# Graph block with a routed feed-forward part: four expert slots share a pass through the first layer, both products in float32r halves

## The chip, the cores and the metric

The kernel runs on one core of a Trainium2 chip. The metric is the device time of one execution in microseconds, the median of three runs.

## What is computed

For 6250 nodes of 256 features the block adds a relational graph layer and a linear attention to x, and then a routed feed-forward part. Only the last one is touched by what follows:

```python
# xf: layer norm of the sum so far, (6250, 256); E = 8 experts, hidden width 1024
H = gelu(xf @ W1 + b1, approximate=False)
probs = softmax(H @ Wg + bg)
assign = argmax(probs)
for e in range(8):
    y = H @ Wd[e] + bd[e]
    out = out + where(assign == e, probs[:, e:e+1] * y, 0.0)
return x + out
```

## The kernel before

The program is a row of stages, each a block of its own on all engines; a stage starts when the one before it has ended everywhere. `edges` and `relations` (to about 750 us) build a table of messages, `moments` and `readout` (to about 3007 us) do the attention and sum the gathered edges, and three stages do the feed-forward part:

- `gate` (lines 1105 to 1295, 3010 to 3354 us): seven batches of seven tiles of 128 nodes. SyncE loads x1 (line 1151), VectorE and ScalarE normalise, TensorE transposes, multiplies by W1 (line 1280) and by Wg (line 1269). x and its norm go to `rows` in device memory. Beside this GpSimd's queue loads Wd and bd (lines 1165 and 1167), 8 MB and 1 MB, at its start.
- `choose` (lines 1298 to 1442, to about 3443 us): softmax and argmax on VectorE, each node's place in a list sorted by expert, and 49 indirect DMAs of GpSimd that scatter node number and probability into `order` (line 1361). Each batch of seven scatters first copies its indices and entries (lines 1355, 1356). The lists are cut into SLOTS = 56 slots of 128 nodes, each with one expert.
- `experts` (lines 1445 to 1580): one slot after another. SyncE reads the slot's list into om (line 1484) once the slot four before it is finished. GpSimd turns the node numbers to integers (line 1493), gathers the rows into xs (line 1496) two slots ahead, and stores res by an indirect DMA (line 1505). TensorE transposes the rows (line 1556), multiplies by W1 in float32 (line 1567; eight chunks of 128 hidden units, two halves of the 256 inputs), ScalarE applies gelu (line 1522), TensorE multiplies by the expert's Wd (line 1575), VectorE adds the bias (line 1540) and scales and adds x (line 1544). A float32 product is two passes in the trace. The transposes of slot t+1 stand in TensorE's order between the first layer and the projection of slot t. The expert's number is read into a register on VectorE (line 1537) and TensorE (line 1560).

`after(engine, semaphore, value)` is a wait that falls away when the value isn't positive. `keep` holds buffers that outlive a stage. `relations` uses float32r already: its matrices are split into a rounded high part and the rest (lines 344, 350, 398), and three products of the halves (line 437) replace one in float32.

Of the kernel before, what the change touches and what calls it, by code (L numbers as in the profile page):

```python
# [21 lines left out]
ALU = mybir.AluOpType  # L22
# [6 lines left out]
P = 128  # L29
# [244 lines left out]
def relations(nc, keep, x, table):  # L274
# [3 lines left out]
    with Scope(nc) as s:  # L278
        xs = s.sb("r_x", [P, 2, C])
        sq = s.sb("r_sq", [P, C])  # L280
# [51 lines left out]
        def _(act):  # L332
            def square(n, k):
                act.wait_ge(xc_ready, n)
                nc.scalar.activation(sq[:], xs[:, k, :], ACT.Square).then_inc(squared, 1)
# [31 lines left out]
        def _(v):  # L367
# [7 lines left out]
            def normalise(n, k):  # L375
                v.wait_ge(squared, n)
                step(nc.vector.tensor_reduce(var[:], sq[:], AX_X, ALU.add))
# [69 lines left out]
class Gather:  # L447
# [4 lines left out]
    def __init__(self, nc, s, keep, table, first, per, tag, counted=0):  # L452
# [8 lines left out]
        self.where_ready, self.pool_go = s.sem("where_ready"), s.sem("pool_go")  # L461
# [639 lines left out]
DEEP, LEAD = 4, 2  # L1101
assert SLOTS % DEEP == 0


def gate(nc, keep, x1, rows, Wd, W1, b1, Wg, bg, bd, order):


    with Scope(nc) as s:
# [50 lines left out]
        def _(pool):  # L1159
# [138 lines left out]
def choose(nc, keep, order):  # L1298
# [3 lines left out]
    with Scope(nc) as s:  # L1302
# [9 lines left out]
        slot = s.sb("c_slot", [P, 2, LB], I32)  # L1312
        entry = s.sb("c_entry", [P, TILES, 2])
        held = s.sb("c_held", [P, 2, LB, 2])
# [8 lines left out]
        consts, exps, sel_ready, counted, placed, slot_ready, pool_go, steps, shifted = (s.sem(n) for n in (  # L1323
            "consts", "exps", "sel_ready", "counted", "placed", "slot_ready", "pool_go", "dve_steps", "shifted"))
        scattered = s.sems("scattered", 2)
        block = s.block()
        batches = TILES // LB
        n_consts = 8

        @block.gpsimd  # L1330
        def _(pool):
# [32 lines left out]
            for k in range(2):  # L1364
                pool.wait_ge(scattered[k], 16 * LB * (batches // 2 + 1 - k))
# [298 lines left out]
```

## Time and profile before

| | |
|---|---|
| median of three runs | 3880.79 us (3876.03 to 3885.76) |
| the profiled execution | 3882.18 us, its span 3880.5 us |
| TensorE busy (products / weight loads) | 3385.4 us, 87% / 2825.5 us |
| VectorE, ScalarE, GpSimd busy | 1781.5, 794.6, 1924.2 us |
| mean granted clock of TensorE | 0.905 of 2.4 GHz |
| gate, choose, experts | 3010 to 3354, 3354 to 3443, 3451 to 3880 us |

The clock is given as a share of full speed: 1.00 is 2.4 GHz and 0.50 is 1.2 GHz. Times within the profile are microseconds from the start of the span, unless marked ns. PE is TensorE, PEld its weight loads, DVE VectorE, ACT ScalarE, POOL GpSimd, SP SyncE; a q behind a name is the engine's instruction queue. In square brackets stands how long the engine sat idle before a piece and what released it; busy time of PE is modelled from pipelined products and doesn't mean full rate, so distances between starts are the better measure of it.

### The profile page before, as it was taken

Reading aid. Unit: us, or ns where it says so; the run is one execution under the profiler, and the core shown is the slowest. Engines: PE = TensorE matmul, PEld = TensorE weight load, DVE = VectorE, ACT = ScalarE, POOL = GpSimd, SP = SyncE. Lnnn points to the kernel's source line nnn. Section 1 sums busy time; section 2 is a strip of 40 time slices with the busy share of each in tenths; the row PEclk is TensorE's granted clock in tenths of the full one; section 3 lists DMA queues with packets and bytes.
Section 4 is the critical chain, followed back from the end, with each engine's and each line's share of the span. In section 5 each row is a group of like instructions: output and inputs, shape, how many; then the busy total and the mean of one; then the engine's idle time right before and its main releaser. Section 6 shows DMA issues by size and latency. Waiting matters only on the chain. (4 is left out here: it accounts for less than half of the span.)

```text
span 3880.5 us, 63162 instructions
## 1 busy us (share of the span) xinstructions
PE 3385.4 (87%) x21285; PEld 2825.5 (73%) x21286; DVE 1781.5 (46%) x3941; ACT 794.6 (20%) x1877; POOL 1924.2 (50%) x1887
## 2 busy tenths in 40 slices
PE   4999999778888888799999999999998499639998
PEld 3888888545555555698989898988988366439998
DVE  5444444467666666544544454544543333201111
ACT  2222222100000000122222222222221133113332
POOL 0000000167777777577777777777776000143232
PEclk8999999889888898788989989889898699769999
DMA  3444444423333333233333333333333511001111
GB/s 134 199 198 196 198 199 199 187 76 96 97 96 97 97 96 98 70 106 99 103 101 101 104 101 104 99 100 103 100 103 87 181 57 57 20 20 54 54 52 39
DMA packets 140549, 415.42 MB, mean 107 GB/s; under 512 B 41794, under 2 KB 66874, under 8 KB 134098
## 3 DMA queue, kind: packets, MB, share of 16 engines
q0 software_dynamic: 88752, 243.07, 21.7%
q1 hardware_dynamic: 51746, 171.74, 11.2%
q8 instruction: 24, 0.39, 0.0%
q14 instruction: 27, 0.22, 0.0%
HBM read 260.04 MB, written 155.57 MB: 107 GB/s over the span
## 5 line engine op out<-in xcount | busy, mean ns | idle before, releaser
L493 POOL DMA_INDIRECT g_queries_rows<-table,k_idxT x980 | 1089.0, 1111 | 325.4 <-issue 288.3
L493 POOL DMA_INDIRECT g_keys_rows<-table,k_idxT x588 | 615.9, 1047 | 252.3 <-issue 171.2
L522 PE MATMUL g_queries_sum<-g_queries_hot,g_queries_rows 128*128 128x64 f32 x3920 | 507.7, 286 | 94.6 <-DMA g_queries_rows<-table,k_idxT 84.5
L522 PEld LDWEIGHTS g_queries_sum<-g_queries_hot,g_queries_rows 128*128 128x128 f32 x3920 | 488.3, 203 | 108.8 <-issue 102.0
L437 PE MATMUL r_acc<-r_w_high,r_xT 128*128 128x512 f32 x1960 | 538.2, 393 | 11.4 <-DVE r_xT L390 11.4
L816 ACT COPY q_fT<-q_turned 128x512 f32<-128x512 f32 x441 | 255.7, 587 | 978.4 <-PE q_turned L925 978.3
L937 PE MATMUL q_y<-k_mom,q_fT 128*128 128x66 f32 x3136 | 435.7, 285 | 0.0
L437 PEld LDWEIGHTS r_acc<-r_w_high,r_xT 128*128 128x128 f32 x1960 | 365.3, 188 | 85.8 <-issue 11.7
L937 PEld LDWEIGHTS q_y<-k_mom,q_fT 128*128 128x128 f32 x3136 | 410.4, 204 | 17.0 <-issue 17.0
L522 PEld LDWEIGHTS g_keys_sum<-g_keys_hot,g_keys_rows 128*128 128x128 f32 x2352 | 303.7, 209 | 152.9 <-issue 135.5
L522 PE MATMUL g_keys_sum<-g_keys_hot,g_keys_rows 128*128 128x64 f32 x2352 | 323.1, 296 | 101.5 <-DMA g_keys_rows<-table,k_idxT 76.6
L318 POOL DMA_DIRECT2D r_x<-in_x_dram x48 | 26.0, 542 | 656.0 <-PE r_turned L422 617.9
L307 DVE COPY k_aggT<-r_acc 128x512 f32<-128x512 f32 x245 | 169.1, 690 | 321.3 <-PE r_acc L437 321.3
L437 PE MATMUL r_acc<-r_w_low,r_xT 128*128 128x512 f32 x980 | 303.1, 390 | 0.0
L553 DVE TENSOR_TENSOR m_kk<-m_kd 128x1024 f32<-128x1024 f32 x196 | 239.8, 1223 | 64.7 <-PE m_acc L714 58.4
L925 PE MATMUL q_turned<-k_ident,q_qq 128*128 128x128 f32 x1568 | 260.4, 300 | 5.3 <-DVE q_qq L553 4.9
L553 DVE TENSOR_TENSOR q_qq<-q_qd 128x1024 f32<-128x1024 f32 x196 | 239.5, 1223 | 48.4 <-PE q_turned L925 42.1
L712 PE MATMUL m_acc<-m_kk,m_v 128*33 128x512 f32 (+1 forms) x784 | 245.6, 710 | 5.2 <-DVE m_kr L560 5.2
L307 ACT COPY k_aggT<-r_acc 128x512 f32<-128x512 f32 x245 | 143.9, 587 | 507.7 <-PE r_acc L437 507.7
L925 PEld LDWEIGHTS q_turned<-k_ident,q_qq 128*128 128x128 f32 x1568 | 216.3, 168 | 20.3 <-DVE q_qq L553 5.7
L531 DVE TENSOR_TENSOR k_aggT<-k_aggT,g_queries_sum 128x128 f32 x245 | 70.1, 286 | 346.9 <-PE g_queries_sum L522 346.9
L1567 PEld LDWEIGHTS f_hp<-f_xT,k_w 128*128 128x128 f32 x1792 | 210.9, 193 | 3.8 <-DVE f_xT L1532 1.0
(243 smaller groups left out, 3974.1 us busy)
## 6 DMA issues: line engine op xcount, KB each, us to landing
table<-k_aggT SPq DMA_DIRECT2D x49, 2560.0 KB, 7.5
g_queries_rows<-table,k_idxT POOLq DMA_INDIRECT x980
rows<-n_both SPq DMA_DIRECT2D x7, 1792.0 KB, 6.4
g_keys_rows<-table,k_idxT POOLq DMA_INDIRECT x588
k_wd<-in_L_ffn_Wd_dram POOLq DMA_DIRECT2D x8, 1024.0 KB, 19.5
x<-q_res SPq DMA_DIRECT2D x49, 128.0 KB, 2.0
n_both<-x SPq DMA_DIRECT2D x7, 896.0 KB, 5.1
r_x<-in_x_dram POOLq DMA_DIRECT2D x48, 128.0 KB, 2.3
```

Source lines behind the costliest of these rows:

```text
L307: copy(rows[:, k, c * 512:(c + 1) * 512], acc[:, c % BANKS, :]).then_inc(emptied[c % 2], 1)
L318: pool.dma_start(xs[:, k, :], x[bass.ds((n - 1) * P, P), :]).then_inc(loaded[k], 16)
L437: last = nc.tensor.matmul(acc[:, c % BANKS, :], xT[:, k, a, kc, :], w[:, kc, c * RPC:(c + 1) * RPC, :].rearrange("p r o -> p (r o)"), star ...
L493: self.nc.gpsimd.indirect_dma_start(self.rows[:, j, t, :], None, self.table, bass.IndirectOffsetOnAxis(ap=self.keep.idxT[:, col:col + 1], ...
L522: last = self.nc.tensor.matmul(self.sum[:, j % 2, k * WIN:(k + 1) * WIN], self.rows[:, j, t, k * P:(k + 1) * P], self.hot[:, j, t, :], sta ...
L531: self.nc.vector.tensor_tensor(self.keep.aggT[:, :, bass.ds(node, WIN)], self.keep.aggT[:, :, bass.ds(node, WIN)], self.sum[:, j % 2, 0:KC ...
L553: nc.vector.tensor_tensor(out[:, hp * n:(hp + 1) * n].rearrange("p (h s d) -> p h s d", s=SHIFTS, d=D), plain, shifted, ALU.mult).then_inc ...
L712: last = nc.tensor.matmul(acc[p0:p0 + DV, hp, :], v1[0:m, h, :], kk[0:m, h * n:(h + 1) * n], start=first, stop=is_last(i), skip_group_chec ...
L816: nc.scalar.copy(fT[:, b % RING], turned[:, b % 2]).then_inc(copied, 1)
L925: last = nc.tensor.transpose(turned[:, b % 2, n, :], a, keep.ident[:])
L937: last = nc.tensor.matmul(y[:, hp * DV2:(hp + 1) * DV2], fT[:, b % RING, n, :], m, start=False, stop=(b == FCH - 1), skip_group_check=True)
L1567: last = nc.tensor.matmul(hp[:, b, c, :], keep.w1[:, kc, n * P:(n + 1) * P], xT[:, kc, :], start=(kc == 0), stop=(kc == KC - 1))
```

## The change

The 56 slots go through `experts` in 14 rounds of four. The x of a round is transposed into one PSUM tile of 2 x 512 columns and split into a high half (ScalarE's rounding copy to float32r) and a low half (VectorE's subtraction). For each of the 8 chunks of hidden units, six float32r products 512 columns wide (high W1 by high x, low by high, high by low, two input halves) fill one PSUM bank; gelu works in place there, and its result is split into h_high and h_low, in a ring of three chunks. The projection of a chunk runs LAG = 2 chunks behind: per slot three float32r products with h as the stationary operand and 256 columns of the expert's Wd. VectorE's `finish(r - 1)` (bias, scale, add, for four slots) stands behind chunk 2 of round r; TensorE's `turn(r + 1)` stands behind the hidden products of chunk 3 of round r. om, node and xs hold eight slots, and the list of a slot is loaded when the slot eight before it is finished. GpSimd's order is: fetch round 0; then for each round fetch the next one and store this one. All loops are unrolled.

W1 and Wd are kept as high and low halves. They are loaded (Wd in eight parts through two buffers), rounded by ScalarE and subtracted by VectorE in `choose`, behind VectorE's own steps there; the loads stand on SyncE. The gate keeps a W1 of its own in float32. The loads of Wd and bd leave the gate. The scatters of `choose` read their indices and entries in place, on one semaphore. In `relations` the buffer for squares becomes a part of keep.logit, and some buffers and semaphores have another lifetime.

```diff
-        sq = s.sb("r_sq", [P, C])
+        sq = keep.logit[:].rearrange("p t e -> p (t e)")[:, 0:C]
...
-            for c in range(HC):
-                pool.dma_start(keep.wd[:, c].rearrange("p (e o) -> p e o", o=C),
-                               Wd[:, c * P:(c + 1) * P, :].rearrange("e p o -> p e o")).then_inc(keep.wd_loaded, 16)
-            pool.dma_start(keep.bd[:], bd.rearrange("e c -> (e c)").partition_broadcast(P)).then_inc(keep.wd_loaded, 16)
...
-            def scatter(i, k, use):
-                after(pool, scattered[k], 16 * LB * (use - 1))
-                pool.sem_inc(pool_go, 1)
-                nc.gpsimd.tensor_copy(slot[:, k], where[:, bass.ds((i - 1) * LB, LB)]).then_inc(slot_ready, 1)
-                nc.gpsimd.tensor_copy(held[:, k], entry[:, bass.ds((i - 1) * LB, LB), :]).then_inc(slot_ready, 1)
-                pool.wait_ge(slot_ready, 2 * i)
-                pool.sem_inc(pool_go, 1)
-                for t in range(LB):
-                    m = LAST if isinstance(i, int) and i == batches and t == LB - 1 else P
-                    nc.gpsimd.indirect_dma_start(order, bass.IndirectOffsetOnAxis(ap=slot[0:m, k, t:t + 1], axis=0),
-                                                 held[0:m, k, t, :], None).then_inc(scattered[k], 16)
-            pairs(pool, scatter, batches)
-            for k in range(2):
-                pool.wait_ge(scattered[k], 16 * LB * (batches // 2 + 1 - k))
+            for t in range(TILES):
+                m = LAST if t == TILES - 1 else P
+                nc.gpsimd.indirect_dma_start(order, bass.IndirectOffsetOnAxis(ap=where[0:m, t:t + 1], axis=0),
+                                             entry[0:m, t, :], None).then_inc(scattered, 16)
+            pool.wait_ge(scattered, 16 * TILES)
...
+        @block.sync
+        def _(sp):
+            sp.dma_start(w1[:], W1.rearrange("(k p) h -> p k h", p=P)).then_inc(w1_loaded, 16)
+            sp.dma_start(keep.bd[:], bd.rearrange("e c -> (e c)").partition_broadcast(P)).then_inc(bd_loaded, 16)
+            for c in range(HC):
+                after(sp, low_ready, c if c >= 2 else 0)
+                sp.dma_start(wd[:, c % 2].rearrange("p (e o) -> p e o", o=C),
+                             Wd[:, c * P:(c + 1) * P, :].rearrange("e p o -> p e o")).then_inc(wd_loaded[c % 2], 16)
+            sp.wait_ge(bd_loaded, 16)
         @block.scalar
         def _(act):
             act.wait_ge(shifted, 1)
             nc.scalar.activation(prob[:], logit[:], ACT.Exp).then_inc(exps, 1)
+            act.wait_ge(w1_loaded, 16)
+            nc.scalar.copy(keep.w1_high[:], w1[:]).then_inc(high_ready, 1)
+            for c in range(HC):
+                act.wait_ge(wd_loaded[c % 2], 16 * (c // 2 + 1))
+                nc.scalar.copy(keep.wd_high[:, c, :], wd[:, c % 2]).then_inc(high_ready, 1)
...
+            def low(n):
+                v.wait_ge(high_ready, n + 1)
+                if n == 0:
+                    nc.vector.tensor_tensor(keep.w1_low[:], w1[:], keep.w1_high[:].bitcast(F32),
+                                            ALU.subtract).then_inc(low_ready, 1)
+                else:
+                    nc.vector.tensor_tensor(keep.wd_low[:, n - 1, :], wd[:, (n - 1) % 2],
+                                            keep.wd_high[:, n - 1, :].bitcast(F32), ALU.subtract).then_inc(low_ready, 1)
...
+ROUND = 4
+ROUNDS = SLOTS // ROUND
+SLOT_RING = 2 * ROUND
+H_RING, LAG = 3, 2
...
+        xs = s.sb("f_xs", [P, SLOT_RING, 2 * C])
+        x_high, x_low = (s.sb(f"f_x_{n}", [P, 2, KC, ROUND * P], F32R) for n in ("high", "low"))
+        h_high, h_low = (s.sb(f"f_h_{n}", [P, H_RING, ROUND * P], F32R) for n in ("high", "low"))
+        res = s.sb("f_res", [P, ROUND, C])
+        turned = s.ps("f_turned", [P, KC, ROUND * P])
+        hp = s.ps("f_hp", [P, 2, ROUND * P])
+        y = s.ps("f_y", [P, 2, 2, 2, C])
...
+            for t in range(SLOTS):
+                after(sp, node_ready, t + 1 - SLOT_RING)
+                after(sp, res_ready, t + 1 - SLOT_RING)
+                off = sp.value_load(keep.offs[0:1, t:t + 1], min_val=0, max_val=EXP * REGION)
+                sp.dma_start(om[:, t % SLOT_RING, :], order[bass.ds(off, P), :]).then_inc(listed[t // ROUND % 2], 16)
+            def fetch(t):
+                k = t % SLOT_RING
+                pool.wait_ge(listed[t // ROUND % 2], 16 * ROUND * (t // SLOT_RING + 1))
+                after(pool, stored[t % ROUND], 16 * (t // ROUND - 1))
+                after(pool, res_ready, t + 1 - SLOT_RING)
                 pool.sem_inc(pool_go, 1)
                 nc.gpsimd.tensor_copy(node[:, k, :], om[:, k, 0:1]).then_inc(node_ready, 1)
+                pool.wait_ge(node_ready, t + 1)
                 pool.sem_inc(pool_go, 1)
                 nc.gpsimd.indirect_dma_start(xs[:, k, :], None, rows_flat,
+                                             bass.IndirectOffsetOnAxis(ap=node[:, k, :], axis=0)).then_inc(gathered[t // ROUND % 2], 16)
+            def put(t):
+                pool.wait_ge(res_ready, t + 1)
+                nc.gpsimd.indirect_dma_start(out, bass.IndirectOffsetOnAxis(ap=node[:, t % SLOT_RING, :], axis=0),
+                                             res[:, t % ROUND, :], None, bounds_check=N - 1,
+                                             oob_is_err=False).then_inc(stored[t % ROUND], 16)
+            for j in range(ROUND):
+                fetch(j)
+            for r in range(ROUNDS):
+                if r + 1 < ROUNDS:
+                    for j in range(ROUND):
+                        fetch((r + 1) * ROUND + j)
+                for j in range(ROUND):
+                    put(r * ROUND + j)
...
+            def split(r):
+                act.wait_ge(turned_sem, r + 1)
+                after(act, h_summed, HC * (r - 1))
+                nc.scalar.copy(x_high[:, r % 2], turned[:]).then_inc(x_high_ready, 1)
+            split(0)
+            for m in range(steps):
+                r, c = m // HC, m % HC
+                act.wait_ge(h_summed, m + 1)
+                nc.scalar.activation(hp[:, m % 2, :], hp[:, m % 2, :], ACT.Gelu,
+                                     bias=keep.b1T[:, c:c + 1]).then_inc(h_ready, 1)
+                act.wait_ge(h_ready, m + 1)
+                after(act, y_ready, m + 1 - H_RING)
+                nc.scalar.copy(h_high[:, m % H_RING, :], hp[:, m % 2, :]).then_inc(h_high_ready, 1)
+                if c == 5 and r + 1 < ROUNDS:
+                    split(r + 1)
         @block.vector
+            def split(r):
+                v.wait_ge(x_high_ready, r + 1)
+                nc.vector.tensor_tensor(x_low[:, r % 2], turned[:], x_high[:, r % 2].bitcast(F32),
+                                        ALU.subtract).then_inc(x_low_ready, 1)
+            def finish(r):
+                v.wait_ge(y_ready, HC * (r + 1))
+                for j in range(ROUND):
+                    t = r * ROUND + j
+                    e = v.value_load(keep.which[0:1, t:t + 1], min_val=0, max_val=EXP - 1)
+                    nc.vector.tensor_tensor(product(r, j), product(r, j), keep.bd[:, bass.ds(e * C, C)],
+                                            ALU.add).then_inc(z_ready, 1)
+                    v.wait_ge(z_ready, t + 1)
+                    after(v, stored[j], 16 * r)
+                    v.wait_ge(gathered[r % 2], 16 * ROUND * (r // 2 + 1))
+                    nc.vector.scalar_tensor_tensor(out=res[:, j, :], in0=product(r, j),
+                                                   scalar=om[:, t % SLOT_RING, 1:2], in1=xs[:, t % SLOT_RING, C:2 * C],
+                                                   op0=ALU.mult, op1=ALU.add).then_inc(res_ready, 1)
+            split(0)
+            for m in range(steps):
+                r, c = m // HC, m % HC
+                v.wait_ge(h_high_ready, m + 1)
+                after(v, y_ready, m + 1 - H_RING)
+                nc.vector.tensor_tensor(h_low[:, m % H_RING, :], hp[:, m % 2, :], h_high[:, m % H_RING, :].bitcast(F32),
+                                        ALU.subtract).then_inc(h_low_ready, 1)
+                if c == 5 and r + 1 < ROUNDS:
+                    split(r + 1)
+                if c == LAG and r > 0:
+                    finish(r - 1)
+            finish(ROUNDS - 1)
         @block.tensor
+            def turn(r):
+                after(pe, x_low_ready, r)
+                pe.wait_ge(gathered[r % 2], 16 * ROUND * (r // 2 + 1))
+                for j in range(ROUND):
+                    k = (r * ROUND + j) % SLOT_RING
+                    for c in range(KC):
+                        last = nc.tensor.transpose(turned[:, c, j * P:(j + 1) * P], xs[:, k, c * P:(c + 1) * P],
+                                                   keep.ident[:])
                 last.then_inc(turned_sem, 1)
+            def hidden(m):
+                r, c = m // HC, m % HC
+                if c == 0:
+                    pe.wait_ge(x_high_ready, r + 1)
+                    pe.wait_ge(x_low_ready, r + 1)
+                after(pe, h_low_ready, m - 1)
+                products = [(w, a, kc) for w, a in ((keep.w1_high[:], x_high), (keep.w1_low[:], x_high),
+                                                    (keep.w1_high[:], x_low)) for kc in range(KC)]
+                for n, (w, a, kc) in enumerate(products):
+                    last = nc.tensor.matmul(hp[:, m % 2, :], w[:, kc, c * P:(c + 1) * P], a[:, r % 2, kc, :],
+                                            start=(n == 0), stop=(n == len(products) - 1))
+                last.then_inc(h_summed, 1)
+            def project(m, chosen):
+                r, c = m // HC, m % HC
+                if c == 0:
+                    after(pe, res_ready, ROUND * (r - 1))
+                pe.wait_ge(h_high_ready, m + 1)
+                pe.wait_ge(h_low_ready, m + 1)
+                for j in range(ROUND):
+                    high, low = (a[:, m % H_RING, j * P:(j + 1) * P] for a in (h_high, h_low))
+                    e = bass.ds(chosen[j] * C, C)
+                    for n, (a, w) in enumerate(((high, keep.wd_high[:, c, :]), (high, keep.wd_low[:, c, :]), (low, keep.wd_high[:, c, :]))):
+                        last = nc.tensor.matmul(product(r, j), a, w[:, e], start=(c == 0 and n == 0 and j % 2 == 0),
+                                                stop=(c == HC - 1 and n == 2), skip_group_check=True)
                 last.then_inc(y_ready, 1)
+            turn(0)
+            chosen = None
+            for m in range(steps + LAG):
+                if m < steps:
+                    hidden(m)
+                    if m % HC == 3 and m // HC + 1 < ROUNDS:
+                        turn(m // HC + 1)
+                if m >= LAG:
+                    if (m - LAG) % HC == 0:
+                        t = (m - LAG) // HC * ROUND
+                        chosen = [pe.value_load(keep.which[0:1, t + j:t + j + 1], min_val=0, max_val=EXP - 1)
+                                  for j in range(ROUND)]
+                    project(m - LAG, chosen)
...
+        keep.w1_high, keep.w1_low = (s.sb(f"k_w1_{n}", [P, KC, HID], F32R) for n in ("high", "low"))
+        keep.wd_high, keep.wd_low = (s.sb(f"k_wd_{n}", [P, HC, EXP * C], F32R) for n in ("high", "low"))
```

## Rows read from the trace of the kernel before

**Rows 1.** table of stages: us; busy PE, PEld, DVE, ACT, POOL; granted clock; DMA share, GB/s.
```profile
3455.00:3881.00 426.00, 408.52 (x2800) 384.68 (x2800) 74.73 (x168) 129.25 (x449) 121.72 (x167) 0.98 0.18 50
```

**Rows 2.** chain that ended last, second slot: start us, us, what.
```profile
3468.50 3.57 PE f_hp L1567 x32
3472.29 3.46 PE f_y L1575 x16
```

**Rows 3.** timeline, TensorE in the table stage (float32r).
```profile
501.13 1.07 PE L437 MATMUL r_acc<-r_w_high,r_xT 128*128 128x512 f32 x4
502.49 1.07 PE L437 MATMUL r_acc<-r_w_high,r_xT 128*128 128x512 f32 x4
```

**Rows 4.** timeline, weight loads in the key stage.
```profile
1000.03 1.86 PEld L522 LDWEIGHTS g_keys_sum<-g_keys_hot,g_keys_rows 128*128 128x128 f32 x16 [0.96 <-issue]
```

**Rows 5.** groups by form: busy us, mean ns of one, idle before.
```profile
L816 ACT COPY q_fT<-q_turned 128x512 f32<-128x512 f32 x441 | 255.7, 587 | 978.4 <-PE q_turned L925 978.3
L1188 ACT ACTIVATE n_h<-n_hp,k_b1T 128x448 f32<-128x448 f32 x112 | 70.6, 634 | 180.9 <-PE n_hp L1280 180.8
L631 DVE TENSOR_TENSOR m_kv<-m_proj,k_bias_qkv 128x512 f32<-128x512 f32 x49 | 33.9, 692 | 19.3 <-PE m_proj L701 19.3
L398 DVE TENSOR_TENSOR r_w_low<-k_aggT,r_w_high 128x1024 fp32r<-128x1024 f32 x10 | 11.4, 1217 | 0.0
L1540 DVE TENSOR_TENSOR f_z<-f_y,k_bd 128x256 f32<-128x256 f32 x56 | 23.8, 425 | 174.6 <-PE f_y L1575 174.6
```

**Rows 6.** line 1537, the load of the expert's number on VectorE's queue.
```profile
L1537 DVEq TENSOR_LOAD <-k_which x56: 300/304/327, 3465.1 to 3860.3; - x56
```

**Rows 7.** timeline, around the end of one slot.
```profile
3599.52 0.48 DVE L1544 SCALAR_TENSOR_TENSOR f_res<-f_z,f_om,f_xs 128x256 f32<-128x256 f32 x1
3600.84 0.34 SPq L1484 DMA_DIRECT2D f_om<-order  x1
3600.93 1.01 POOL L1505 DMA_INDIRECT out_dram<-f_res,f_node  x1 [4.24 <-DVE f_res L1544]
```

**Rows 8.** DMA issues: KB each, median us from issue to landing.
```profile
f_om<-order SPq DMA_DIRECT2D x56, 1.0 KB, 1.7
f_xs<-rows,f_node POOLq DMA_INDIRECT x56, 3.4
```

**Rows 9.** timeline, the start of the expert stage.
```profile
3451.16 3.68 SPq L1484 DMA_DIRECT2D f_om<-order  x4
3453.04 0.18 POOL L1493 CAST f_node<-f_om 128x1 int32<-128x1 f32 x1 [9.75 <-DMA f_om<-order]
3454.11 0.99 POOL L1496 DMA_INDIRECT f_xs<-rows,f_node  x1 [0.89 <-DMA f_om<-order]
3456.15 0.98 POOL L1496 DMA_INDIRECT f_xs<-rows,f_node  x1 [0.85 <-POOL f_node L1493]
3458.89 1.44 PE L1567 MATMUL f_hp<-f_xT,k_w 128*128 128x128 f32 x5 [0.59 <-DVE f_xT L1532]
```

**Rows 10.** table of short stretches, columns as in rows 1.
```profile
2992.00:2994.00 2.00, 0.00 (x0) 0.00 (x0) 0.00 (x0) 0.00 (x0) 0.00 (x0) 1.00 1.08 101
2996.00:2998.00 2.00, 2.00 (x12) 2.00 (x11) 0.00 (x0) 0.00 (x0) 0.00 (x0) 0.50 0.00 0
3460.00:3462.00 2.00, 2.00 (x11) 2.00 (x11) 0.00 (x0) 0.00 (x0) 0.00 (x0) 0.50 0.32 113
3464.00:3466.00 2.00, 2.00 (x16) 1.87 (x15) 0.42 (x1) 1.99 (x9) 0.00 (x0) 1.00 0.00 0
```

**Rows 11.** timeline, the last store.
```profile
3868.72 0.98 POOL L1505 DMA_INDIRECT out_dram<-f_res,f_node  x1 [6.00 <-DVE f_res L1544]
```

**Rows 12.** line 1151, the loads of x1 in the gate.
```profile
DMA to landing us min/median/max: 5.0/5.1/31.4
```

**Rows 13.** timeline, GpSimd between two batches of scatters.
```profile
3383.07 0.97 POOL L1361 DMA_INDIRECT order<-c_held,c_slot  x1 [0.30 <-issue]
3385.18 0.98 POOL L1361 DMA_INDIRECT order<-c_held,c_slot  x1 [0.81 <-POOL c_held L1356]
```

More of the change, by code:

```diff
@@ L1100, with gate @@
 REGION = (TILES + 1) * P
-DEEP, LEAD = 4, 2
-assert SLOTS % DEEP == 0
-def gate(nc, keep, x1, rows, Wd, W1, b1, Wg, bg, bd, order):
+def gate(nc, keep, x1, rows, W1, b1, Wg, bg, order):
     with Scope(nc) as s:
@@ L1295, in _, with choose @@
             pairs(pe, body, batches)
-def choose(nc, keep, order):
+def choose(nc, keep, order, Wd, W1, bd):
     with Scope(nc) as s:
@@ L1434, in _ @@
             nc.vector.tensor_scalar(keep.offs[:], o2[:], float(EXP * REGION), None, ALU.min)
+            low(0)
+            for c in range(HC):
+                low(c + 1)
         @block.tensor
@@ L1442, in _ @@
             nc.tensor.matmul(counts[:, 0:TILES * EXP], keep.ones[:], flat, start=True, stop=True).then_inc(counted, 1)
+ROUND = 4
+ROUNDS = SLOTS // ROUND
+SLOT_RING = 2 * ROUND
+H_RING, LAG = 3, 2
+assert SLOTS % ROUND == 0
 def experts(nc, keep, rows, order, out):
     with Scope(nc) as s:
-        om = s.sb("f_om", [P, DEEP, 2])
-        node = s.sb("f_node", [P, DEEP, 1], I32)
-        xs = s.sb("f_xs", [P, DEEP, 2 * C])
-        xT = s.sb("f_xT", [P, KC, P])
-        h = s.sb("f_h", [P, HC, P])
@@ L1453, in experts @@
-        z = s.sb("f_z", [P, C])
-        res = s.sb("f_res", [P, DEEP, C])
-        turned = s.ps("f_turned", [P, 512])
-        hp = s.ps("f_hp", [P, 2, 4, P])
-        y = s.ps("f_y", [P, 2, 512])
-        listed, gathered, stored = (s.sems(n, DEEP) for n in ("listed", "gathered", "stored"))
-        node_ready, pool_go, turned_sem, xT_ready, h_summed, h_ready, y_ready, z_ready, res_ready = (s.sem(n) for n in (
-            "node_ready", "pool_go", "turned", "xT_ready", "h_summed", "h_ready", "y_ready", "z_ready", "res_ready"))
+        om = s.sb("f_om", [P, SLOT_RING, 2])
@@ new lines, in experts @@
+        node = s.sb("f_node", [P, SLOT_RING, 1], I32)
+        xs = s.sb("f_xs", [P, SLOT_RING, 2 * C])
[5 more added lines that the diff above has]
+        y = s.ps("f_y", [P, 2, 2, 2, C])
+        listed, gathered = s.sems("listed", 2), s.sems("gathered", 2)
@@ L1475, in ahead, with product @@
-        def ahead(t, k, i, n):
-            return t + n, (k + n) % DEEP, i + (k + n) // DEEP
+        steps = ROUNDS * HC
+        def product(r, j):
+            return y[:, r % 2, j // 2, j % 2, :]
         @block.sync
         def _(sp):
-            def body(t, k, i):
-                after(sp, res_ready, t - DEEP)
-                off = sp.value_load(keep.offs[0:1, bass.ds(t - 1, 1)], min_val=0, max_val=EXP * REGION)
-                sp.dma_start(om[:, k, :], order[bass.ds(off, P), :]).then_inc(listed[k], 16)
-            slots(sp, body)
+            for t in range(SLOTS):
[3 more added lines that the diff above has]
+                sp.dma_start(om[:, t % SLOT_RING, :], order[bass.ds(off, P), :]).then_inc(listed[t // ROUND % 2], 16)
@@ L1513, in _ @@
+            for j in range(ROUND):
[6 more added lines that the diff above has]
+                    put(r * ROUND + j)
+            for k in range(ROUND):
+                pool.wait_ge(stored[k], 16 * ROUNDS)
         @block.scalar
         def _(act):
[L1515 to L1523 removed]
```

170 lines of the change are left out of this document (48 added, 122 removed).

## The prediction

> **What bounds the kernel now.** I read the table of stages first, for the expert stage is the last one and nothing runs beside its end. TensorE is busy 408.5 of its 426 us [rows 1]. The chain of waits names only TensorE there: per slot 3.57 us of first layer (32 passes, 112 ns each), 3.46 us of projection (16 passes, 216 ns each) and 0.22 us of transposes between them, 7.25 us in all, with the same steps for each slot [rows 2]. Everything else (gelu, the lists, the gathers, the stores) lies beside it. Four slots cost 29.0 us: this is the number that a round of the new code has to beat. Then I looked for what the other engines take for one slot, since the change regroups them: ScalarE, VectorE and the two DMA queues have room, but each of their steps has a latency that the present order hides by working one or two slots ahead.
>
> **TensorE's work in a round of four.** The nearest rows for a float32r product are those of the table stage: groups of six products 512 wide start 1.36 us apart, 227 ns each [rows 3]. The hidden layer takes six such products per chunk: 1.36 us. The projection takes 12 products of 256 columns per chunk (4 slots x 3). No row shows that width in float32r. Bounds: half of 227 below, 113 ns; above, a weight load that doesn't overlap. A load and a product 64 wide follow each other every 111 ns (16 loads in 1.86 us, the last one 0.19) [rows 4], so a load costs at most that and hides beside a product; if it didn't, a product would take about 111 + 113 = 224 ns. I take 120 ns, so 1.44 us per chunk (ends 1.35 and 2.7). Eight transposes at 0.11 are 0.9 us. A round is 8 x 1.36 + 8 x 1.44 + 0.9 = 23.3 us against 29.0. If TensorE alone set the time, the stage would shrink by 14 x 5.7 = 80 us. The Trainium skill ("TensorE: Matmul & The Clock Gate", LDWEIGHTS) puts a load at 107 ns for 128 columns. By that, laid end to end with the product, a chunk of projection would take 2.6 us; the 111 ns per load and product together speak against it.
>
> **ScalarE and VectorE in a round.** Per chunk ScalarE does a gelu of 512 columns (448 take 634 ns, so about 0.70) and a copy of 512 (587 ns), VectorE one subtraction of 512 out of PSUM (692 ns); the split of x adds about 1.1 and 1.2 us per round [rows 5]. That is some 12 us on ScalarE and 11 on VectorE with the four finishing pairs (425 and about 480 ns [rows 5, 6]): neither is the bound. A chunk's h is ready 2.3 us after its last product (0.16 + 0.70 + 0.59 + 0.69 and three semaphore steps), and the next but one hidden chunk starts 4.2 us after it: no wait.
>
> **The new wait.** Here I follow one buffer, xs, which holds two rounds (SLOT_RING = 8), and the three places that handle it. TensorE transposes round r+2 right after chunk 3 of round r+1. VectorE finishes round r (and frees its slots of om, node and xs) after chunk 2 of round r+1, since `finish(r - 1)` stands at c == LAG. SyncE loads the list of a slot of round r+2 only once the slot eight before it is finished, and GpSimd's program has fetch(r+2) behind put(r). So the whole fetch of a round starts when chunk 2 ends, and TensorE asks for it one chunk later; the projection behind the transposes is blocked with it. From the end of hidden chunk 2:
> - 2.3 us until VectorE has h_low of chunk 2;
> - four finishing pairs. One pair is 0.95 us; the load of the expert's number on VectorE's queue (0.30 us and register steps, 0.7 in all) is hidden only behind the second instruction of the pair before [rows 6]: 1.18 us per slot, 4.6 us for four;
> - SyncE issues the last list 0.84 us after res (3600.00 to 3600.84), the four stores of GpSimd start 0.93 us after each res and lie beside it [rows 7]. The list lands in 1.7 us [rows 8] and GpSimd picks it up at 1.88 (3451.16 to 3453.04) [rows 9]: 2.7 us;
> - cast to gather 1.07 us, and fetches follow each other every 2.04 us (3454.11, 3456.15) [rows 9]: the fourth gather is issued 1.07 + 3 x 2.04 = 7.2 us later;
> - it lands in 3.4 us [rows 8], 3.5 with TensorE's wake-up.
>
> Together 20.3 us, of which TensorE covers 2.8 (one projection, one hidden chunk). It stands still for 17.5 us in each of the 12 rounds from turn(2) to turn(13); turn(1) was fetched at the start. What is queued behind the waiting transposes: seven projection chunks and the hidden chunks 4 to 7; who waits for them: all that follows, as y of this round is what frees the next slots. So it is a closed loop and not a hiccup.
>
> **The clock in it.** TensorE stands still in 2992 to 2994 at a granted clock of 1.00, and in 2996 to 2998, busy again, it has 0.50 (1.2 GHz). After the idle stage of choosing it starts its products at 3458.89 [rows 9], is at 0.50 in 3460 to 3462 and back at 1.00 (2.4 GHz) in 3464 to 3466 [rows 10]. A wait of 17.5 us is longer than the gap at 2992, so each round begins at 1.2 GHz, for some 5.5 us of work if it goes as at 3458.89, which costs 2.7 us. The Trainium skill ("TensorE: Matmul & The Clock Gate", HAM oscillation) has this as a rule: a DMA wait per tile makes every tile start cold. By that rule the price is paid 12 times, 32 us, and the trace agrees on both edges; without it the sum would be 32 us lower.
>
> **The loop's period** is 20.3 plus TensorE's part from the transposes to the end of the next chunk 2: 0.9 + 7 x 1.44 + 7 x 1.36 + 2.7 = 23.2 us. 43.5 us, against 29.0 now. The four loads of experts' numbers on TensorE's queue (about 2.6 us) come after chunk 2, where TensorE has 17.5 us to spare, and cost nothing.
>
> **The expert stage, laid out** (from the first list on):
> - start: four lists 1.11 us apart, 5.1 us to GpSimd's first cast, 7.2 to the fourth gather, 3.5 landing, transposes cold and the two splits 4.9 us: 20.8 us to the first product (before: 7.7 us, 3451.2 to 3458.9 [rows 9]);
> - to the end of chunk 2 of round 1: about 34 us (cold start, a pause for the first gelu with its table load, 11 hidden and 8 projection chunks);
> - 11 periods: 478.5;
> - wait for turn(13): 20.3;
> - the rest of TensorE's work: 0.9 + 12 x 1.36 + 15 x 1.44 + 2.7 = 41.5;
> - the last finish 4.8, 0.9 to the last store, and from there 11.8 us to the end as now (3868.72 to 3880.5) [rows 11].
>
> Sum 612.6 us against 429.3 now (3451.2 to 3880.5): +183.3.
>
> **The rest of the change.** Wd and bd no longer load at the start of the gate. There the first x1 load lands after 31.4 us, the median one after 5.1 [rows 12], and the whole chain of the first batch waits for it. With 2.4 MB in front of and beside it instead of 11.7 MB I expect a landing after about 8: -23 us (ends -19 and -26). Moved to SyncE at the start of choosing, w1, bd and two parts of wd are there before VectorE is free, which is some 5 us after the first scatter (what is left for it then works on one partition). From there each part costs a load, a copy (1.9 us) and a subtraction (2.3, twice 1217 ns less its fixed part [rows 5]), two in flight: about 11 us per pair, so some 40 us with the last six parts. The scatters cover them: 48 of them at 1.27 us are 61 us [rows 13]. A lower end below nothing has no reason here; above, were each load as slow as the first x1 load beside everything else (31 us), three pairs would take over 100 us and the stage would end some 45 us late. I take nothing, since only these loads run then. The scatters themselves lose the copies between batches: 2.11 us from start to start there instead of 1.27 (3383.07 to 3385.18) [rows 13], six times, and about as much at the start: -6 us. The aliased sq buffer and the semaphores cost nothing: the same instructions on another address, in a stage bound by TensorE.
>
> **Sum.** +183 - 23 - 6 = +154 on a span of 3880.5: 4034.5, and with the 1.7 us that this run has beyond its span, 4036. The profiled run is 1.4 us above the median of three, so I predict 4035.
>
> **Rivals.** (a) The fetch runs ahead after all and TensorE is the bound (something in my order of the queues is wrong). Then the 12 waits of 17.5 and their 2.7 us of clock are gone: 4035 - 242 = 3793. For it: the fetch of round 1 does run ahead. Against it: the code of all three queues, and no row that shortens the 11 us of GpSimd and landing. It decides from a fetch that starts more than 17 us sooner. Chance 0.05. (b) The weight load of a 256-wide float32r product isn't hidden: 224 instead of 120 ns. Of 112 chunks at 1.25 us more, a few lie beside the wait: about +130, 4165. Against: the 111 and 227 ns rows. Chance 0.07. (c) The clock stays at 1.2 GHz through the busy part of every round, because only half of each period is busy: 12 x 17.8 more, about 4250. Against: both returns to 1.00 came within 6 us of work. Chance 0.04. (d) Both a shorter chain (expert's numbers loaded early, quicker gathers, 3 us per round) and a full gate gain: 3995. Inside the forecast's own range.
>
> **How the numbers follow.** The loop repeats 12 times, so an error of 3 us in its period is 36 us; with the ends of the projection (113 ns) and of the gate and loads the forecast's own range is 3985 to 4105, chance 0.84, and it leaves out (a), (b) and (c). A measurement of this kernel tells 0.3% from no change. Faster 0.05, same 0.01, slower 0.94.
>
> **What would show it.** Stage table of the new kernel: expert stage 600 us long, TensorE busy about half of it, granted clock clearly under 0.98. TensorE's idle time ahead of f_turned, put down to the DMA of f_xs, near 12 x 17.5 us; POOL waits for the DMA of f_om once per round; transposes 43 to 44 us apart. The product of 256 columns at about 120 ns. The gate's first x1 load at 8 us, its stage about 23 us shorter. Wrong if transposes come every 23 us, if TensorE waits elsewhere in the round (for f_h), or if SyncE's first expert list isn't near 3422 (3451 less the 29 us of the two gains).

## The result, and the profile after

The changed kernel takes 4051.2 us (median of four, 4046.9 to 4055.1), the kernel before 3879.9 (3876.0 to 3885.8): 1.044 times as long [1.0422, 1.0458]. The forecast was 4035, range 3985 to 4105. The profiled execution has a span of 4053.5 us against 3880.5: 173.0 more. Each stage is measured between the starts of the same instructions in both traces.

| stage | before | after | difference | forecast |
|---|---|---|---|---|
| all ahead of the gate | 3010.7 | 3022.1 | +11.4 | 0 |
| gate (to the first constant of choosing) | 343.7 | 318.2 | -25.5 | -23 |
| choosing (to the first expert list) | 96.8 | 104.6 | +7.8 | -6 |
| experts (to the end) | 429.3 | 608.6 | +179.3 | +183.3 |

The first row is spread at least in part. In the eight profiles of the changed kernel and its variants, whose earlier stages are the same, the gate starts anywhere from 3016.8 to 3030.1 us. But in both profiles without the change it starts sooner, at 3010.7 and 3013.3. Whether the change has a part in the 11.4 us isn't shown.

The table of stages of the changed kernel, which answers to [rows 1] (us; busy PE, PEld, DVE, ACT, POOL; granted clock; DMA share, GB/s): gate, choosing, experts.

```profile
3022.00:3340.00 318.00, 294.36 (x1429) 202.46 (x1429) 102.41 (x105) 99.92 (x140) 1.61 (x2) 0.91 0.19 66
3340.00:3445.00 105.00, 2.98 (x4) 1.18 (x4) 38.54 (x57) 18.89 (x11) 63.68 (x57) 0.50 0.35 101
3445.00:4053.00 608.00, 361.86 (x2128) 322.16 (x2128) 144.62 (x238) 154.10 (x239) 120.89 (x168) 0.78 0.12 36
```

TensorE, busy 96% of the expert stage before, is busy 60% of it now (361.9 of 608 us), and the granted clock of the stage is 0.78 instead of 0.98. The table of waits says for what (engine, line, waited for: us in total, times, longest):

```profile
DVE f_h_low L1580 <- ACT f_h_high L1550: 412.8, 98, 21.3
ACT f_hp L1546 <- PE f_hp L1610: 408.9, 111, 23.2
POOL out_dram L1519 <- DVE f_res L1571: 400.3, 14, 34.6
PE f_turned L1596 <- DMA f_xs<-rows,f_node: 208.9, 12, 18.2
```

The last line is the one that matters: 12 waits ahead of the transposes, 17.4 us each. The longer waits of the other three engines run beside it, since all of them wait for TensorE in turn. The chain of work that ended last, one round of it:

```profile
3560.37 1.94 PE f_turned L1596 x8
3562.32 2.56 PE f_y L1624 x12
3564.88 1.54 PE f_hp L1610 x6
3566.42 1.42 PE f_y L1624 x12
3567.84 1.40 PE f_hp L1610 x6
...
3581.94 1.42 PE f_hp L1610 x6
3583.38 0.67 ACT f_hp L1546
3584.07 0.59 ACT f_h_high L1550
3584.69 0.33 DVE f_h_low L1580
...
3588.30 0.50 DVE f_res L1571
3588.87 0.42 SPq L1498
...
3591.03 1.75 DMA f_om<-order
```

and from there the timeline of GpSimd, with the last finish ahead of it and the next transposes behind:

```profile
3589.51 0.48 DVE L1571 SCALAR_TENSOR_TENSOR f_res<-f_y,f_om,f_xs 128x256 f32<-128x256 f32 x1
...
3592.95 0.18 POOL L1510 CAST f_node<-f_om 128x1 int32<-128x1 f32 x1 [0.78 <-DMA f_om<-order]
3594.31 1.00 POOL L1513 DMA_INDIRECT f_xs<-rows,f_node  x1 [1.17 <-issue]
...
3600.31 0.96 POOL L1513 DMA_INDIRECT f_xs<-rows,f_node  x1 [0.81 <-POOL f_node L1510]
```

Chunk 2 ends at 3583.36. 6.63 us later the fourth res is ready (3589.99). 2.96 later GpSimd starts the first of the four casts (3592.95), for which it waits until all four lists have landed. The fourth gather is issued 7.36 after that (3600.31), and the transposes start 3.39 later, at 3603.70. Together this is 20.3 us (20.4 as the mean of the twelve rounds), and 23.0 from the transposes to the end of chunk 2. The last eleven periods are 43.3 us on average, against 29.0 for four slots before.

### The profile page after: what moved, and what is told of

It is laid out like the page before. It is cut to its first block and busy times, and to the rows that moved or that the text cites. A ratio compares the mean times of both kernels' runs of the same rounds, so it can differ in the third digit from the quotient of the medians.

```text
span 4053.5 us, 61241 instructions
## 1 busy us (share of the span) xinstructions
PE 3343.0 (82%) x20613; PEld 2766.7 (68%) x20613; DVE 1872.8 (46%) x4020; ACT 836.2 (21%) x1676; POOL 1935.5 (48%) x1864
## 5 line engine op out<-in xcount | busy, mean ns | idle before, releaser
L437 PE MATMUL r_acc<-r_w_high,r_xT 128*128 128x512 f32 x1960 | 537.2, 393 | 11.4 <-DVE r_xT L390 11.4
L437 PEld LDWEIGHTS r_acc<-r_w_high,r_xT 128*128 128x128 f32 x1960 | 365.7, 189 | 85.3 <-issue 11.7
L1596 PE MATMUL f_turned<-k_ident,f_xs 128*128 128x128 f32 x112 | 26.3, 414 | 317.8 <-DMA f_xs<-rows,f_node 317.8
L1580 DVE TENSOR_TENSOR f_h_low<-f_hp,f_h_high 128x512 fp32r<-128x512 f32 x112 | 77.2, 690 | 412.8 <-ACT f_h_high L1550 412.8
L1519 POOL DMA_INDIRECT out_dram<-f_res,f_node x56 | 55.3, 988 | 413.3 <-DVE f_res L1571 400.3
```

What stands on the lines that cost most here:

```text
L437: last = nc.tensor.matmul(acc[:, c % BANKS, :], xT[:, k, a, kc, :], w[:, kc, c * RPC:(c + 1) * RPC, :].rearrange("p r o -> p (r o)"), star ...
L1580: nc.vector.tensor_tensor(h_low[:, m % H_RING, :], hp[:, m % 2, :], h_high[:, m % H_RING, :].bitcast(F32), ALU.subtract).then_inc(h_low_re ...
```

## The experiments

Each ratio compares a run with the kernel before, measured again beside it: 3882.4 us for late_turn, warm and lists, 3883.9 for open_loop and before_wd_late, 3887.5 for no_low and best. A period is the time from the transposes of one round to those of the next, averaged over the last eleven.

**late_turn: the transposes four chunks later.** The wait can be a fixed loop through the buffer, or something of the transposes themselves. If it is the loop, TensorE now has four more chunks of work (hidden layer and projection) to do while the fetch runs.

```diff
-                if c == 5 and r + 1 < ROUNDS:
+                if c == 7 and r + 1 < ROUNDS:
                     split(r + 1)
...
-                    if m % HC == 3 and m // HC + 1 < ROUNDS:
+                    if m % HC == 7 and m // HC + 1 < ROUNDS:
                         turn(m // HC + 1)
```

(The first pair of lines stands twice, for ScalarE and for VectorE.)

> The changed kernel with one thing moved: the transposes of the next round and the split behind them stand after chunk 7 and not after chunk 3. Theory (closed loop finish, list, fetch, transposes): TensorE now does four more chunks (4 x 2.8 = 11.3 us) while the fetch runs, so its wait falls from 17 us to about 6 per round; the split then lies on the path (about 1.2 us, and the clock is cold for part of it). Period of the transposes 31 to 33 us instead of 43.3, time about 3919 us. Rival 1 (TensorE is the bound, or waits for something in the round itself such as h): period stays at 43, time 4051. Rival 2 (the fetch is bound by its own transfers and not started late): the wait stays 17 us wherever it stands, time 4050 or more.

3919.6 us (3917.2 to 3922.0), 1.010 times the kernel before [1.0078, 1.0125]. The same line of the table of waits, 5.7 us each instead of 17.4:

```profile
PE f_turned L1596 <- DMA f_xs<-rows,f_node: 68.6, 12, 6.4
```

The period is 32.2 us. With three constants changed and no work removed, the loss falls from 171.3 to 37.2 us. From the end of chunk 2 to the transposes it is still 20.4 us on average, as in the changed kernel, though four chunks more lie between. So the fetch takes its time from the end of chunk 2, wherever TensorE asks for it: it is a closed loop that starts there.

**warm: what the clock costs.** 70 products without a use ahead of the wait keep TensorE busy in it.

```diff
                 after(pe, x_low_ready, r)
+                if r >= 2:
+                    for n in range(70):
+                        nc.tensor.matmul(turned[:, n % 2, :], keep.w1_high[:, 0, 0:P], x_high[:, (r - 1) % 2, 0, :],
+                                         start=True, stop=True)
```

> The changed kernel with 70 float32r products of 512 columns, whose results nobody reads, put ahead of the wait for the gathers in rounds 2 to 13 (they write the tile that the transposes overwrite): 15.9 us of work in a wait of 16.9. Theory (the clock falls in each wait and costs some 2.7 us of each round): granted clock near 1.00 in the expert stage, period 43.3 - 2.7 = 40.6, time about 4019 us. Rival (the clock costs nothing, as what it slows lies beside other work): 4051. If the products ran longer than the wait the time would be above 4051.

4026.8 us (4024.7 to 4039.7), ratio 1.0376 [1.0358, 1.0394]. The table of stages for 480 us of the loop shows a full clock:

```profile
3500.00:3980.00 480.00, 465.70 (x2533) 396.29 (x2531) 118.59 (x197) 122.50 (x191) 103.73 (x144) 0.99 0.14 40
```

The period falls from 43.3 to 41.8 only. From the first transpose to the first product of the next hidden chunk it is 4.17 us on average in the changed kernel and 2.34 here in nine rounds of twelve; the other three start with a part of it slow after all (3.09 to 3.93). The slow stretch reaches into that hidden chunk. The round of the chain above, in the changed kernel (columns as in the table of stages):

```profile
3560.00:3562.00 2.00, 1.63 (x9) 1.66 (x9) 0.00 (x0) 0.00 (x0) 0.00 (x0) 0.50 0.00 0
3562.00:3564.00 2.00, 2.00 (x11) 2.00 (x10) 0.00 (x0) 0.00 (x0) 0.00 (x0) 0.50 0.04 8
3564.00:3566.00 2.00, 2.00 (x10) 1.76 (x9) 0.00 (x0) 0.00 (x0) 0.00 (x0) 0.73 0.00 0
3566.00:3568.00 2.00, 2.00 (x16) 1.88 (x15) 0.23 (x1) 1.25 (x2) 0.00 (x0) 1.00 0.00 0
```

With the hidden chunk it is 5.86 us on average (5.06 to 6.45) against 3.74. The clock thus costs 2.1 us a round, some 25 in all, where I had 2.7 and 32; the run gets 1.5 of it back. Keeping the clock up leaves the loop as it is.

**lists: the lists and their casts a round early.** This takes one link out of the chain and leaves the gathers behind the stores.

```diff
-        om = s.sb("f_om", [P, SLOT_RING, 2])
+        om = s.sb("f_om", [P, SLOTS, 2])
...
-                after(sp, res_ready, t + 1 - SLOT_RING)
```

(node too has 56 entries; one cast serves a round and stands ahead of the stores of the round before.)

> The changed kernel with room for the lists and node numbers of all 56 slots: SyncE loads a round's lists once GpSimd has made the node numbers of two rounds before, and GpSimd makes a round's numbers with one copy a round early. The gathers still stand behind the stores of the finished round. Theory (every step between the last res and the last gather is in the loop): list load 2.7 us and three of the casts go, stores 1.27 us apart come in; from the last res to the landing 9.7 instead of 13.4 us, period 39.6, time about 4007 us. Rival (the list's load and the casts are hidden by the stores and the loop closes elsewhere): no change, 4051.

4010.5 us (4000.2 to 4013.5), ratio 1.0327 [1.0304, 1.035]; period 39.9, waits of 14.0 us. With the list and three of the casts out of the chain, and the stores in it, the loop is 3.4 us shorter, where 3.7 were expected. Most of it is elsewhere.

**open_loop: gathers ahead of the stores, too.** With lists' edits, the eight first gathers are issued at the start and those of round r + 2 ahead of the stores of round r; the finish follows chunk 1, the transposes chunk 6.

```diff
             for r in range(ROUNDS):
-                if r + 1 < ROUNDS:
+                if r + 2 < ROUNDS:
+                    nodes(r + 2)
                     for j in range(ROUND):
-                        fetch((r + 1) * ROUND + j)
+                        fetch((r + 2) * ROUND + j)
...
-                if c == LAG and r > 0:
+                if c == 1 and r > 0:
```

> The changed kernel with the loop opened: lists and node numbers of all slots as in the run with lists ahead; a round's gathers stand ahead of the stores of the round that frees their buffers; VectorE finishes a round after chunk 1 instead of 2; transposes and split stand after chunk 6 instead of 3. Counted from the end of hidden chunk 1: finished slots at 3.3 to 6.9 us, gathers issued 4.2 to 7.9, landed at 11.4; the transposes are asked for at 14.0. Theory (only the loop costs time, TensorE's work is 23.5 us per round): TensorE never waits for a gather after the first rounds, clock near 1.00, expert stage about 375 us instead of 609, time about 3817 us, 1.6% below the kernel before. Rival (something else of the change bounds the round once the wait is gone: the four loads of experts' numbers, the split of x, gelu in place): period 26 us or more, time 3850 or more.

3822.7 us (3814.8 to 3831.2), ratio 0.9836 [0.9816, 0.9856]: the same mathematics, and 1.6% less than the kernel before. The table of stages:

```profile
3500.00:3700.00 200.00, 198.46 (x1266) 177.02 (x1265) 83.26 (x138) 90.88 (x142) 68.34 (x77) 1.00 0.23 67
```

TensorE is the bound: no transposes after round 0 wait for a gather, the period is 24.1 us, and the expert stage is 381.2 us long instead of 429.3. This is the gain that lay in TensorE's work, which the order of the queues had turned into a loss: 14 x 4.9 = 69 us, less 14.8 for a later first product (22.5 us after the first list instead of 7.7) and 4.5 for a longer tail behind the last one. The run changes several places at once (room for the lists, the order on GpSimd, the finish, the transposes), so it doesn't say what each is worth.

**before_wd_late: the gate's gain by itself.** In the kernel before, GpSimd issues the loads of Wd only when the first x1 load has landed.

```diff
+            pool.wait_ge(x1_loaded, 16)
             for c in range(HC):
                 pool.dma_start(keep.wd[:, c].rearrange("p (e o) -> p e o", o=C),
```

> The kernel before, with one wait added: GpSimd starts the loads of Wd and bd in the gate once the first x1 load has landed. Theory (the first x1 load lands after 31.4 us because 9 MB of Wd and bd share the DMA engines with it): it lands after some 7 us, the gate is 24 us shorter, Wd is there long before the experts, time 3856 us. Rival (the small strided loads of Wg, b1 and bg ahead of it on SyncE's queue are what it waits for): no change, 3880 us.

3869.3 us (3866.9 to 3877.5), ratio 0.996 [0.9945, 0.9976]; the gate is 328.8 us long, 15 shorter rather than 25.5. The landing of the x1 loads (line 1151) and of the stores of rows (1153):

```profile
DMA to landing us min/median/max: 4.7/5.1/7.0
```

```profile
DMA to landing us min/median/max: 6.3/6.6/19.0
```

The first load is quick, but the store of the first batch now shares the queues with Wd, and the second x1 load stands behind it until 3058.04. The wait moved from one transfer to the next. The changed kernel, where these loads don't run in the stage at all, has the gain of 25.5 us: its x1 loads land in 4.6/4.9/7.2, the first one in 7.2 instead of 31.4.

**one_input and no_low: what slows the scatters.** Choosing became 7.8 us longer with fewer steps in it. The timeline of the changed kernel:

```profile
3363.85 0.96 POOL L1348 DMA_INDIRECT order<-c_entry,c_where  x1 [0.31 <-issue]
3364.36 2.27 DVE L1382 TENSOR_TENSOR k_w_low<-c_w,k_w_high 128x2048 fp32r<-128x2048 f32 x1
3365.12 6.75 POOL L1348 DMA_INDIRECT order<-c_entry,c_where  x1 [0.30 <-issue]
3366.56 4.47 DVE L1385 TENSOR_TENSOR k_wd_low<-c_wd,k_wd_high 128x2048 fp32r<-128x2048 f32 x2
3372.17 0.96 POOL L1348 DMA_INDIRECT order<-c_entry,c_where  x1 [0.30 <-issue]
```

One scatter takes 6.75 us instead of 0.96. It starts within the first of three subtractions and ends (3371.87) 0.84 us after the third (3371.03). In one_input, VectorE's subtraction for Wd has one input instead of two:

```diff
-                    nc.vector.tensor_tensor(keep.wd_low[:, n - 1, :], wd[:, (n - 1) % 2],
-                                            keep.wd_high[:, n - 1, :].bitcast(F32), ALU.subtract).then_inc(low_ready, 1)
+                    nc.vector.tensor_scalar(keep.wd_low[:, n - 1, :], wd[:, (n - 1) % 2], 0.0, None,
+                                            ALU.mult).then_inc(low_ready, 1)
```

> The changed kernel with VectorE's subtraction for the low half of Wd in the choosing stage replaced by a product with zero that reads one buffer instead of two; the low half of Wd is zero, so the third product of the projection adds nothing. Theory (GpSimd's scatters stand still while VectorE reads two buffers of SBUF): the scatters come 1.27 us apart throughout, 49 of them take 62 to 64 us instead of 77, and the whole 13 us less, 4038. Rival 1 (any long VectorE instruction, or the load of Wd itself, holds the scatters): 77 us and 4051 as before.

4051.0 us, one execution. Its timeline:

```profile
3366.90 2.27 DVE L1382 TENSOR_TENSOR k_w_low<-c_w,k_w_high 128x2048 fp32r<-128x2048 f32 x1
3367.67 4.62 POOL L1348 DMA_INDIRECT order<-c_entry,c_where  x1 [0.30 <-issue]
3369.11 2.34 DVE L1385 TENSOR_SCALAR k_wd_low<-c_wd 128x2048 fp32r<-128x2048 f32 x2
3372.59 0.96 POOL L1348 DMA_INDIRECT order<-c_entry,c_where  x1 [0.30 <-issue]
```

The form with one input lasts 1.17 us instead of 2.24, and this scatter again ends 0.84 us after the last of the three. Its first subtraction, for W1, still has two inputs, but later scatters stand beside a form with one input alone:

```profile
3389.00 1.26 DVE L1385 TENSOR_SCALAR k_wd_low<-c_wd 128x2048 fp32r<-128x2048 f32 x1 [6.74 <-ACT k_wd_high L1371]
3389.00 1.38 POOL L1348 DMA_INDIRECT order<-c_entry,c_where  x1 [0.30 <-issue]
...
3393.02 1.23 DVE L1385 TENSOR_SCALAR k_wd_low<-c_wd 128x2048 fp32r<-128x2048 f32 x1 [2.76 <-ACT k_wd_high L1371]
3393.20 1.87 POOL L1348 DMA_INDIRECT order<-c_entry,c_where  x1 [0.30 <-issue]
```

There are six of these, of 1.38 to 1.87 us; in the changed kernel the six behind the long one take 1.91 to 2.96. So my theory that two inputs are needed falls. From the first to the last scatter it is 69.1 us instead of 75.6. no_low leaves of VectorE's subtractions only eight columns a part; the low halves of W1 and Wd are left out, so the output is not the block's:

```diff
-                    nc.vector.tensor_tensor(keep.w1_low[:], w1[:], keep.w1_high[:].bitcast(F32),
+                    nc.vector.tensor_tensor(w1[:, 0, 0:8], w1[:, 0, 0:8], keep.w1_high[:, 0, 0:8].bitcast(F32),
                                             ALU.subtract).then_inc(low_ready, 1)
...
```

(The same for Wd, and the products that read the low weights read the high ones.)

> The changed kernel without the low halves of W1 and Wd: VectorE subtracts 8 columns of each part instead of 2048, and the products that would read the low weights read the high ones. Loads, ScalarE's copies and the number of products stay. The run with one input left open whether VectorE's work at all or the load of Wd stretches the scatters (69 us instead of 77, each long one ending with a VectorE instruction). Theory (any long VectorE instruction on SBUF holds GpSimd's scatter): the 49 scatters run 1.26 us apart from first to last, 62 to 63 us, lists start 15 us sooner after the start of choosing (90 instead of 105 us), time about 4036. Rival (the loads of Wd on the same DMA engines, or ScalarE's copies, stretch them): 70 us or more as with one input, time near 4045.

4045.1 us (4038.9 to 4051.2), ratio 1.0407 [1.0382, 1.0432]. The scatters (line 1348) of the changed kernel, then of no_low:

```profile
L1348 POOL DMA_INDIRECT order<-c_entry,c_where x49: 954/958/6754, 3359.5 to 3435.1; - x49
```

```profile
L1348 POOL DMA_INDIRECT order<-c_entry,c_where x49: 955/960/1560, 3368.6 to 3429.8; - x49
```

61.2 us from the first to the last, and the first list is 90.0 us behind the start of choosing instead of 104.6. The same loads and ScalarE's same copies run beside them, so it is VectorE's subtractions that cost the 14.6 us. The whole times of both runs say little, since their gates start 2.0 and 8.0 us later than that of the changed kernel.

**best: both cures.** open_loop, and the low halves made by TensorE (w and minus its high half, each times the identity, summed in PSUM) and copied out by ScalarE.

```diff
+                for q in range(4):
+                    after(pe, emptied, 4 * (n - 1) + q + 1)
+                    nc.tensor.matmul(rest[:, q, :], keep.ident[:], a[:, q * 512:(q + 1) * 512], start=True, stop=False)
+                    last = nc.tensor.matmul(rest[:, q, :], minus[:], high[:, q * 512:(q + 1) * 512],
+                                            start=False, stop=True)
```

> The kernel with the loop opened, and in the choosing stage the low halves on TensorE and ScalarE instead of VectorE: the identity times a part (float32) plus minus the identity times its high half (float32r) in PSUM, 4 x 512 columns per part, copied out by ScalarE. Theory: some 4.4 us of TensorE and 4.3 of ScalarE per part, nine parts done some 60 us after the start of the stage, before the scatters end; scatters undisturbed, 62 us instead of 77. Expert stage unchanged at 24.1 us per round. Time 3822.7 - 15 = 3808 us. Rival (TensorE at 1.2 GHz or ScalarE is slower than the scatters): the stage ends later than 90 us after its start and the gain is smaller or a loss.

3806.0 us (3802.8 to 3814.1), ratio 0.9794 [0.9778, 0.981]. Its first list comes 90.2 us after the start of choosing, 13.8 sooner than in open_loop, and the period is 24.2. The scatters:

```profile
L1351 POOL DMA_INDIRECT order<-c_entry,c_where x49: 955/962/1557, 3360.1 to 3421.3; - x49
```

## Why the prediction was right or wrong

- **The new wait: right.** "SyncE loads the list of a slot of round r+2 only once the slot eight before it is finished", and the wait it makes, 17.5 us forecast and 17.4 measured, 12 times. Its links, forecast and measured: to the fourth res 6.9 and 6.6, list 2.7 and 3.0, gathers 7.2 and 7.4, landing 3.5 and 3.4. The sum is 20.3 in both. late_turn and open_loop show the cause: with 11.3 us more of work beside the fetch the wait shrinks by 11.7, and with the chain cut it is gone.
- **TensorE's part: right in sum, by errors that cancel in part.** "Which costs 2.7 us" was too much: 2.1. Against it, groups of six products with the projection between them take 1.40 us, not 1.36, seven times. That the sum is so close (23.0 for 23.2) is in part luck. The product 256 wide, of which no row existed, comes every 118 ns at a full clock; I took 120. The transposes behind each of the twelve waits take 1.59 us to the first product of the projection, and 0.79 in open_loop, where nothing waits. The Trainium skill ("TensorE: Matmul & The Clock Gate", HAM oscillation) states that a DMA wait per tile makes every tile start cold. The trace agrees, in twelve rounds of twelve.
- **The start: right.** 20.8 us to the first product forecast, 20.1 measured (3444.94 to 3465.07). From there to the end of chunk 2 of round 1 I had "about 34 us", and it is 31.6. With the eleven periods (475.5 for 478.5) this makes the expert stage 4.0 us shorter than the sum, though what follows them is some 2 us longer.
- **The gate: right, a little small.** -23 forecast, -25.5 measured, within the ends of 19 and 26. The first x1 load lands after 7.2 us; I had 8.
- **Choosing: wrong, the sign too.** The step that fails is "The scatters cover them" and, from it, "I take nothing". The splits did end under the scatters, at 3404.98 and long before 3435. The term of -6 us for the copies between batches held by itself: without VectorE's subtractions the first list comes 6.8 us earlier than before the change (90.0 against 96.8). But I priced only what the splits wait for and not what they do to GpSimd, whose scatters they hold: +14.6. The missing term is nine subtractions at 2.3 us, 20 us, as an upper bound; I had ruled out a cost on this side only from slow loads. The Trainium skill ("GPSIMD Engine Reference", Specifications) states that VectorE and GpSimd share their SBUF interfaces, with contention when VectorE's instruction has two SBUF inputs or runs in a 2-port mode. The 6.75 us scatter agrees with it for two inputs. Whether the form with one input in one_input ran in such a mode no run shows; its six scatters of 1.38 to 1.87 us were held all the same.
- **What makes the 19 us between the forecast span (4034.5) and the profiled one (4053.5):** choosing 13.8 and the stages ahead 11.4, less 4.0 of the experts and 2.5 of the gate. Of these, the first is a failed step. For the second the sum had no term; how much of it is the spread of these stages and how much, if any, comes from the change is not shown. The forecast named a sign of being wrong that did come: "if SyncE's first expert list isn't near 3422". It goes out at 3444.9, 23 us later, by the same two terms less the gate's 2.5.
- **The rivals.** (a), TensorE as the bound, did not occur, but open_loop makes it: 3823 against the 3793 that I gave. (b) falls with the 118 ns. (c) falls: in the round shown the granted clock is at 1.00 from 3566 on, 5.6 us after the first transpose at 3560.37. (d)'s shorter chain did not occur: it is as long as forecast.

## What to carry to other kernels

When slots are grouped, the buffer that held several slots of lead holds only two groups: follow from which event it comes free, through every queue, to the first use, and compare this with the work between the two places; here the places of the transposes and the finish, room for all lists and the order of two loops on GpSimd decide between 4% lost and 1.6% won. Before work is put "under" another engine's DMA issues, look at whether those issues come from GpSimd while VectorE reads large tiles of SBUF: most of its time is then added and not hidden (here 14.6 of some 20 us). And a load that slows one transfer can slow the next one when it is moved a little, as in before_wd_late: it was the move out of the stage that gave the whole gain.

## What was not expected of the hardware

- An indirect DMA's issue on GpSimd, 0.96 us by itself, is held while long VectorE instructions run beside it: 6.75 us across three subtractions of 2048 columns, 4.62 with two of them replaced by a form with one input. ScalarE's copies of the same size (1.90 us) and TensorE's products (best) don't hold it: beside them no scatter takes more than 1.56 us.
- A store of 1.8 MB that lands in 6.6 us (median) took 19.0 with the loads of Wd beside it.
- TensorE loses 2.1 us to the clock after each wait of 17 us, and a product of 256 columns of float32r costs 118 ns at 2.4 GHz and 213 ns at 1.2.
